# Conditioning biases on TensorE, x loaded first, unread matmuls at the start, last additions on VectorE: a transformer layer on one core

## Chip, cores, metric

One core of a Trainium2 chip runs the whole kernel. The metric is device time in microseconds (us); smaller is better. The engines are named as in the profile: PE (matmul), PEld (its weight loads), DVE (VectorE), ACT (ScalarE), POOL (GpSimd), and SP, whose queue issues most transfers.

## The reference

x has 2 batches of 1024 rows of 256 float32; `cond` has one row of 256 per batch. The six conditioning rows per batch (shift, scale and gate for attention and for the feed-forward part) come first, and everything after depends on them:

```python
ada = t_emb @ w_ada + b_ada
sh_msa, sc_msa, g_msa, sh_mlp, sc_mlp, g_mlp = jnp.split(ada, 6, axis=-1)
xn = layer_norm(logmap0(x))
xm = expmap0(xn * (1 + sc_msa) + sh_msa)
q, k, v = (_to_heads(plin(xm, w, b)) for w, b in ((w_q, b_q), (w_k, b_k), (w_v, b_v)))
scores = einsum('bhqd,bhkd->bhqk', logmap0(q), logmap0(k)) / sqrt(HD)
out_h = expmap0(einsum('bhqk,bhkd->bhqd', softmax(scores), logmap0(v)))
attn_out = plin(_from_heads(out_h), w_o, b_o)
x = mobius_add(residual, expmap0(g_msa * logmap0(attn_out)))
ff = plin(plin(expmap0(layer_norm(logmap0(x)) * (1 + sc_mlp) + sh_mlp), w_f1, b_f1), w_f2, b_f2)
x_out = x_in + mobius_add(x, expmap0(g_mlp * logmap0(ff)))
```

logmap0, expmap0 and mobius_add are row operations of a hyperbolic space: row norms, tanh, arctanh and scalings. There are 16 heads of 16 numbers.

## The kernel before, in words

The 2048 rows are 16 tiles of 128 partitions, handled in pairs of tiles (chunks 0 to 7; chunks 0 to 3 are batch 0). Each engine has its own program, a list of named jobs such as `za.3`, and the order of the jobs is written out by hand: PE_AT and ACT_AT (lines 127 to 153) hang jobs between 256 numbered exponentials ("units"), `|` standing for one value product; DVE_ORDER, POOL_ORDER and SP_ORDER (lines 154 to 173) are plain lists. HEAD is what comes ahead of unit 0. Nothing reorders jobs at run time: a waiting job holds up all behind it on its engine.

- **Loads** (lines 557 to 571, 639 to 647): x in six pieces. Pieces 0 and 2 go out on SP's queue with the transfer of cond between them, then three pieces of w_ada; pieces 1 and 3 go out on ACT's queue, then b_ada, copied to all 128 partitions (768 KB).
- **Start**: DVE takes row statistics of eight tiles (`x_stats`, line 998) and runs the row norm, an arctanh and a reciprocal root on 128x8 numbers.
- **ada.0 to ada.5** (lines 783 to 796): row pair n%3 of batch n//3 is a product of cond, broadcast over the columns, with 512 columns of w_ada. For ada.0 a product with a row of ones (line 790) puts the bias in; for ada.1 to ada.5 POOL adds b_ada later (lines 623 to 626, printed at the helper's line 1427) and raises `mods_ready`. ACT copies each pair out of PSUM (line 656).
- **Per chunk**: `u` (DVE, modulated rows), `uT` (PE transposes, line 773, copied by ACT), `za`, `zv`, `zb` (PE products with w_qkv, line 765, taken out of PSUM by DVE, line 1435), `split` (ACT squares, line 693; DVE row sums, line 1232, and factors), `parts` (DVE scales q and k, line 1427, casts to float16, line 1254, subtracts for the low parts, line 1427, and copies, lines 1258 to 1261; POOL scales the values, line 1427). SP then sends two transposing transfers each for k and q (`kT`, `qT`, lines 577, 579).
- **Folds** (`foldT`, `foldF`, `foldP`, `foldB`): weight products for the feed-forward part, on PE in HEAD and among the first units.
- **Attention**: for each unit PE computes scores (line 873) into one of three double banks, ACT takes the exponential (line 702), and PE multiplies by the values (line 889). Chunks 4 to 7 (batch 1) are prepared among the units of batch 0.
- **Layer units 0 to 3** (512 rows each): `heads`, `y`, `gy`, `mid`, `x1`, `u2`, `u2T`, `ffG`, `ffF`, `end`. Units 0 to 2 run among the exponentials; unit 3 (`last_unit`, lines 1019 to 1176) runs after the last one, on DVE and ACT in turns. Its last step is u2 = gz*b + x (DVE) plus y (tiles 0 and 1 on POOL, 2 and 3 on DVE), and two stores.

`IN_SPARE` says which PE jobs take the idle accumulator bank instead of a score bank.

## Time and profile before

| | us |
|---|---|
| median of three runs (406.4 to 408.12) | 407.9 |
| the profiled execution | 406.31 |
| its span | 404.1 |
| PE busy | 336.8 (83%) |
| DVE busy | 315.1 (78%) |
| ACT busy | 288.6 (71%) |
| POOL busy | 82.6 (20%) |

The chain of work that ended last is 37% PE, 33% DVE, 16% ACT, 8% issue and 3% DMA. Shares over the whole span say little here: the first 90 us (batch 0 is prepared), the stretch of exponentials up to about 345 us, and the last unit each have their own limit, so the views to read are the tables by stretch, the chain, and each engine's timeline with the waits behind its instructions. Times in the rows count from the start of the span; matmul ends are modelled.

### The profile page before, as it was taken

How to read it: one execution, taken by the hardware profiler on the slowest of the kernel's cores; microseconds unless marked ns; L12 is line 12 of the kernel's file. 1: busy time of each engine (PE TensorE's matmuls, PEld its weight loads, DVE VectorE, ACT ScalarE, POOL GpSimd, SP SyncE). 2: the span in 40 equal slices, each digit the busy share in tenths (PEclk: the TensorE clock that was granted, in tenths of full speed). 3: DMA queues.
4: the chain of work that ended last, by engine and by line, in shares of the span. 5: the costliest groups of instructions: out<-in, count | busy, mean ns of one | idle time of the engine just before them, and what ended most of it. 6: DMA issues, size and time to landing. Idle time of an engine off the chain costs nothing.

```text
span 404.1 us, 6381 instructions
## 1 busy us (share of the span) xinstructions
PE 336.8 (83%) x2094; PEld 127.8 (32%) x2094; DVE 315.1 (78%) x1074; ACT 288.6 (71%) x408; POOL 82.6 (20%) x208
## 2 busy tenths in 40 slices
...
GB/s 280 392 199 2 104 104 3 104 83 22 2 79 27 25 82 1 28 79 0 2 2 0 157 1 2 0 2 0 54 3 0 1 2 2 30 22 1 0 0 53
DMA packets 37920, 19.67 MB, mean 49 GB/s; under 512 B 34560, under 2 KB 34816, under 8 KB 37632
## 3 DMA queue, kind: packets, MB, share of 16 engines
...
## 4 chain that ended last, share of the span: by engine, by line
PE 37%; DVE 33%; ACT 16%; issue 8%; DMA 3%; SPq 1%; DVEq 0%; ACTq 0%
PE acc_ps L889 12%; ACT probs L702 10%; PE sc_ps L873 7%; PE sc_ps L765 6%; PE acc_ps L765 6%; DVE small L1435 5%; DVE small L1427 3%; ACT w_sb L702 3%; DVE proj L1435 3%; DVE parts L1427 3%; DVE small L1232 2%; DVE proj L1427 2%; DVE parts L1254 2%; PE sc_ps L780 2%; DMA x_sb<-in_x 2%
## 5 line engine op out<-in xcount | busy, mean ns | idle before, releaser
L702 ACT ACTIVATE probs<-sc_ps 128x1024 f32<-128x1024 f32 x192 | 183.6, 1042 | 12.9 <-PE sc_ps L873 11.8
L873 PE MATMUL sc_ps<-qT,kT 64*128 64x512 f16 x512 | 84.2, 384 | 16.3 <-ACT probs L702 11.2
L889 PE MATMUL acc_ps<-probs,v 128*17 128x512 f32 x768 | 97.2, 598 | 0.1
L702 ACT ACTIVATE w_sb<-sc_ps 128x1024 f32<-128x1024 f32 x64 | 63.6, 1043 | 8.8 <-PE sc_ps L873 8.8
L873 PEld LDWEIGHTS sc_ps<-qT,kT 64*128 64x128 f16 x512 | 20.0, 93 | 126.9 <-ACT probs L702 84.4
L1427 POOL TENSOR_TENSOR small<-small 128x4 f32<-128x4 f32 (+2 forms) x113 | 44.7, 405 | 51.6 <-DVE small L1427 31.9
L1431 POOL TENSOR_SCALAR small<-small 128x4 f32<-128x4 f32 (+3 forms) x40 | 10.4, 260 | 168.0 <-ACT proj L650 72.5
L889 PE MATMUL acc_ps<-w_sb,v 128*17 128x512 f32 x256 | 34.5, 612 | 0.0
L1435 DVE SCALAR_TENSOR_TENSOR small<-small 128x4 f32<-128x4 f32 (+3 forms) x156 | 29.8, 194 | 4.9
L889 PEld LDWEIGHTS acc_ps<-probs,v 128*17 128x17 f32 x768 | 15.6, 96 | 37.6 <-issue 28.7
L765 PE MATMUL acc_ps<-wqkv_sb,proj 128*128 128x512 f32 (+1 forms) x64 | 24.6, 522 | 1.1 <-DVE proj L1205 0.9
L780 PE MATMUL sc_ps<-qT,kT 128*128 128x512 f16 x34 | 9.8, 456 | 18.2 <-DVE lay L1435 18.2
L1427 DVE TENSOR_TENSOR small<-small 128x4 f32<-128x4 f32 (+2 forms) x128 | 21.0, 175 | 3.4
L765 PE MATMUL sc_ps<-wqkv_sb,proj 128*128 128x256 f32 (+1 forms) x64 | 21.5, 470 | 0.0
L1279 DVE STREAM_TRANSPOSE attn<-acc_ps 128x512 f32<-128x512 f32 x16 | 11.4, 712 | 11.7 <-PE acc_ps L889 11.7
L1435 DVE SCALAR_TENSOR_TENSOR proj<-acc_ps,small,bqkv_sb 128x512 f32<-128x512 f32 (+1 forms) x16 | 9.9, 642 | 11.8 <-POOL small L1432 7.7
L1427 POOL TENSOR_TENSOR v<-proj,small 128x256 f32<-128x256 f32 x8 | 9.7, 1228 | 37.3 <-DVE small L1435 37.3
L693 ACT ACTIVATE lay<-proj 128x768 f32<-128x768 f32 x8 | 6.5, 838 | 14.1 <-DVE proj L1435 14.1
L765 PEld LDWEIGHTS acc_ps<-wqkv_sb,proj 128*128 128x128 f32 x64 | 11.5, 190 | 11.9 <-issue 10.0
L933 DVE CUSTOM_DVE_ANT_0 mods<-qT 128x256 f32<-128x256 f32 x36 | 14.3, 422 | 0.8 <-DVE small L933 0.2
L765 PEld LDWEIGHTS sc_ps<-wqkv_sb,proj 128*128 128x128 f32 x64 | 11.6, 189 | 7.1 <-issue 4.2
L650 ACT ACTIVATE qT<-lay 128x256 f32<-128x256 f32 x16 | 6.5, 423 | 10.1 <-DVE lay L1435 10.1
...
## 6 DMA issues: line engine op xcount, KB each, us to landing
...
kT<-in_b_ada ACTq DMA_DIRECT2D x1, 768.0 KB, 7.1
wqkv_sb<-in_w_qkv SPq DMA_DIRECT2D x1, 768.0 KB, 13.7
...
```

The costliest lines, as they stand in the source:

```text
L702: act.activation(probs_at[kt % RING][:, 2 * (n % 2):2 * (n % 2) + 2], sc_ps[:, SLOT[n]], ACT.Exp, scale=1.0 / math.sqrt(HD)).then_inc(prob ...
L765: mm = pe.matmul(o, lhs(k), rhs(k), start=(k == 0), stop=(k == KD - 1))
L780: pe.matmul(bank, kT[:, B - 1, 0, 0:P], qT[:, B - 1, 0, 0:QW], start=True, stop=True)
L873: mm = pe.matmul(sc_ps[:, SLOT[n], j], kT[rows, b, 2 * hg + n % 2, P * kt:P * (kt + 1)], qT[rows, b, 2 * hg + n % 2, QW * qh:QW * (qh + 1) ...
L889: mm = pe.matmul(acc_ps[32 * j:32 * j + HD + 1, g % 2], v1[:, TB * b + kt, HG * hg + j], probs_at[n % RING][:, j], start=(kt == 0), stop=( ...
L933: return dve.tensor_tensor_reduce(junk, a, a, 1.0, 0.0, ALU.mult, ALU.add, total)
L1232: link(dve.tensor_reduce(ss[:, 3 * H * t:3 * H * (t + 1)], sqs[n][:, t].rearrange("p (h e) -> p h e", e=HD), AX_X, ALU.add))
L1254: his.append(mark(dve.tensor_copy(hi_parts[:, t], z_rows[:, t])))
L1279: dve.transpose(by_query, acc_ps[:, n % 2]).then_inc(bank_free[n % 2], 1)
L1427: return self.eng.tensor_tensor(o, a, b, op)
L1431: return self.eng.tensor_scalar(o, a, s1, None, op1)
L1435: return self.eng.scalar_tensor_tensor(o, a, s, b, op1, op2)
```

## The change

All six pairs of conditioning rows get their bias from a one-row product on PE; POOL's five additions, `mods_ready` and the copy of b_ada to all partitions go away (it is now one partition of 6 KB). cond moves from SP's queue to ACT's, behind x. Ahead of ada.0, PE runs 40 products of the identity that nobody reads. The last unit's four final additions are all on DVE, two tiles at a time. All five order tables and IN_SPARE are new. Two switches that stay 0 (CASTS_ON_ACT, QUERIES_ON_ACT) guard code that is not built.

```diff
+BUSY_BEFORE_Y, BUSY_BEFORE_U2T, BUSY_BEFORE_ADA = 10, 24, 40
 PE_AT = {
-    HEAD: "ada.0 ada.1 uT.0 ada.2 za.0 zv.0 zb.0 uT.1 foldT.0 ada.3 foldT.1 ada.4 foldT.2 foldT.3 za.1 zv.1"
+    HEAD: "ada.0 ada.1 ada.2 ada.3 uT.0 za.0 zv.0 zb.0 uT.1 foldT.0 ada.4 foldT.1 za.1 foldT.2 foldT.3 zv.1"
         " zb.1 foldF.0 uT.2 ada.5 za.2 zv.2 zb.2 uT.3 foldP.0",
-    1: "foldF.1", 4: "za.3", 5: "zv.3", 7: "zb.3", 9: "| |", 11: "|", 12: "|", 13: "|", 16: "| |", 19: "| |",
+    1: "foldF.1", 4: "| za.3", 6: "zv.3", 8: "zb.3 |", 10: "|", 12: "|", 14: "| |", 17: "|", 18: "|",
...
-    236: "| u2T.4 u2T.5 |", 238: "ffG.4 ffG.5", 240: "ffF.4 ffF.5", 242: "|", 243: "|", 246: "|", 247: "|",
+    233: "|", 237: "|", 239: "|", 240: "u2T.4 u2T.5", 241: "ffG.4 ffG.5 ffF.4 ffF.5", 242: "|", 246: "| |",
...
-        " split.1 foldF.0 uT.2 ada.5 uT.3 split.2",
-    1: "foldP.0 foldF.1", 7: "split.3", 22: "foldB.0", 32: "u_sq.4", 35: "split.4", 51: "u_sq.5", 56: "split.5",
+        " uT.2 ada.4 foldF.0 ada.5 uT.3",
+    1: "split.2 foldP.0 foldF.1", 8: "split.3", 21: "foldB.0", 33: "u_sq.4", 37: "split.4", 51: "u_sq.5",
...
 POOL_ORDER = (
-    "u_first.0 u_rest.0 parts.0 parts.1 parts.2 ada.1 ada.2 ada.3 ada.4 ada.5 parts.3 x_rstd.1 u_sq.4"
+    "u_first.0 u_rest.0 parts.0 parts.1 parts.2 parts.3 x_rstd.1 u_sq.4 u_sq.5 u_sq.6 mid.0 mid_tanh.0"
 SP_ORDER = (
-    "kT.0 kT.1 qT.0 qT.1 qT.2 qT.3 kT.2 kT.3 kT.4 kT.5 qT.4 qT.5 kT.6 qT.6 qT.7 kT.7 qT.8 qT.9 kT.8 kT.9"
+    "qT.0 qT.1 kT.0 kT.1 qT.2 qT.3 kT.2 kT.3 kT.4 kT.5 qT.4 qT.5 qT.6 kT.6 kT.7 qT.7 qT.8 qT.9 kT.8 kT.9"
...
-        bada_sb = k_later[:, TB * D:TB * D + 6 * D]
+        bada_sb = k_later[0:1, TB * D:TB * D + 6 * D]
...
             load_x(0)
-            sp.dma_start(cond_sb, cond_t).then_inc(ld_cond, 16)
             load_x(2)
...
-                elif kind == "last_unit":
-                    for t in range(2):
-                        pool.wait_ge(gx_ready, t + 1)
-                        pool.wait_ge(ax_ready, UT + t + 1)
-                        work.add(u2[:, t], u2[:, t], y_sb[:, t]).then_inc(out_added, 1)
-                elif kind == "ada" and n > 0:
-                    drained(pool, kind, n)
-                    pair = mods[:, n // 3, 2 * (n % 3):2 * (n % 3) + 2].rearrange("p m d -> p (m d)")
-                    work.add(pair, pair, bada_sb[:, 512 * (n % 3):512 * (n % 3 + 1)]).then_inc(mods_ready, 1)
...
-            act.dma_start(bada_sb, b_ada.partition_broadcast(P)).then_inc(ld_bada, 16)
+            act.dma_start(cond_sb, cond_t).then_inc(ld_cond, 16)
+            act.dma_start(bada_sb, b_ada.rearrange("(o n) -> o n", o=1)).then_inc(ld_bada, 16)
...
                 if kind == "ada":
+                    bank, filled = take(kind, n)
                     if n == 0:
+                        pe.wait_ge(consts, 1)
+                        for _ in range(BUSY_BEFORE_ADA):
+                            pe.matmul(bank[:, 0:D], identf[:].bitcast(F16)[:, 0:P], identf[:].bitcast(F16), start=True,
+                                      stop=True)
                         pe.wait_ge(ld_cond, 16)
                         pe.wait_ge(bias_ready, 3)
-                    bank, filled = take(kind, n)
                     part = slice(512 * (n % 3), 512 * (n % 3 + 1))
-                    if n == 0:
-                        pe.matmul(bank, one[0:1].to_broadcast([1, P]), bada_sb[0:1, part], start=True, stop=False)
+                    pe.matmul(bank, one[0:1].to_broadcast([1, P]), bada_sb[0:1, part], start=True, stop=False)
...
-                for t in range(UT):
-                    stt(u2[:, t], gz[:, t], b_[:, t:t + 1], x_sb[:, UT * n + t], ALU.mult, ALU.add
-                        ).then_inc(gx_ready, 1)
-                for t in range(2, UT):
-                    dve.wait_ge(gx_ready, t + 1)
-                    dve.wait_ge(ax_ready, UT + t + 1)
-                    ins = tt(u2[:, t], u2[:, t], y_sb[:, t], ALU.add)
-                    if t < UT - 1:
-                        mark(ins)
-                ins.then_inc(out_ready, 1)
+                for half in range(2):
+                    tiles = (2 * half, 2 * half + 1)
+                    for t in tiles:
+                        stt(u2[:, t], gz[:, t], b_[:, t:t + 1], x_sb[:, UT * n + t], ALU.mult, ALU.add
+                            ).then_inc(gx_ready, 1)
+                    for t in tiles:
+                        dve.wait_ge(gx_ready, t + 1)
+                        dve.wait_ge(ax_ready, UT + t + 1)
+                        tt(u2[:, t], u2[:, t], y_sb[:, t], ALU.add).then_inc(out_added, 1)
```

How the tables and the new code move instructions, at three places. **PE from its first instruction to zb.0.** Before (790 is the bias row of ada.0, 794 the ada products, 773 uT.0, 765 za.0, zv.0 and zb.0):

```order
L790 MATMUL sc_ps<-kT,small 128x512
L794 MATMUL sc_ps<-qT,small 128x512 x4
L773 MATMUL acc_ps<-identf,kT 128x128 x4
L794 MATMUL sc_ps<-qT,small 128x512 x2
L765 MATMUL acc_ps<-wqkv_sb,proj 128x512 x2
L765 MATMUL acc_ps<-wqkv_sb,proj 128x256 x4
L765 MATMUL sc_ps<-wqkv_sb,proj 128x512 x2
```

Now (795 the unread products, 800 bias rows, 804 ada products, 780 uT.0, 772 za.0):

```order
L795 MATMUL sc_ps<-identf 128x256 x40
L800 MATMUL sc_ps<-kT,small 128x512
L804 MATMUL sc_ps<-qT,small 128x512 x2
L800 MATMUL sc_ps<-kT,small 128x512
L804 MATMUL sc_ps<-qT,small 128x512 x2
L800 MATMUL sc_ps<-kT,small 128x512
L804 MATMUL sc_ps<-qT,small 128x512 x2
L800 MATMUL sc_ps<-kT,small 128x512
L804 MATMUL sc_ps<-qT,small 128x512 x2
L780 MATMUL acc_ps<-identf,kT 128x128 x4
L772 MATMUL acc_ps<-wqkv_sb,proj 128x512 x2
```

Four ada jobs with a bias row each now stand ahead of uT.0 where two stood, and nothing stands between uT.0 and za.0. **ACT around the first exponentials.** Before (673 and 674 copy foldF.0, 656 copies uT.2, ada.5 and uT.3, 693 is split.2, 702 the exponentials of units 0 and 1):

```order
L673 ACTIVATE fg<-sc_ps 128x384 [waits bank6_full]
L674 ACTIVATE fg<-sc_ps 128x128
L656 ACTIVATE proj<-acc_ps 128x512 [waits bank0_full]
L656 ACTIVATE mods<-sc_ps 128x512 [waits bank7_full]
L656 ACTIVATE proj<-acc_ps 128x512 [waits bank0_full]
L693 ACTIVATE lay<-proj 128x768 [waits bank0_free]
L693 ACTIVATE lay<-proj 128x768 [waits bank7_free]
L702 ACTIVATE probs<-sc_ps 128x1024 [waits scores_ready] x2
```

Now:

```order
L668 ACTIVATE fg<-sc_ps 128x384 [waits bank6_full]
L669 ACTIVATE fg<-sc_ps 128x128
L651 ACTIVATE mods<-sc_ps 128x512 [waits bank7_full]
L651 ACTIVATE proj<-acc_ps 128x512 [waits bank0_full]
L709 ACTIVATE probs<-sc_ps 128x1024 [waits scores_ready] x2
L688 ACTIVATE lay<-proj 128x768 [waits bank0_free]
L688 ACTIVATE lay<-proj 128x768 [waits bank7_free]
```

split.2 stood ahead of the first two exponentials and now stands behind them. **DVE's last instructions** (1435 and 1449 are gz*b + x, 1427 and 1441 with 128x256 the additions). Before:

```order
L1427 TENSOR_TENSOR small<-small 128x4 x3
L1431 TENSOR_SCALAR small<-small 128x4
L1015 RECIPROCAL small<-small 128x4
L1427 TENSOR_TENSOR small<-small 128x4 x2
L1435 SCALAR_TENSOR_TENSOR lay<-lay,small,x_sb 128x256 x4
L1427 TENSOR_TENSOR lay<-lay,qT 128x256 x2
```

Now:

```order
L1445 TENSOR_SCALAR small<-small 128x4
L1025 RECIPROCAL small<-small 128x4
L1441 TENSOR_TENSOR small<-small 128x4 x2
L1449 SCALAR_TENSOR_TENSOR lay<-lay,small,x_sb 128x256 x2
L1441 TENSOR_TENSOR lay<-lay,qT 128x256 x2
L1449 SCALAR_TENSOR_TENSOR lay<-lay,small,x_sb 128x256 x2
L1441 TENSOR_TENSOR lay<-lay,qT 128x256 x2
```

DVE has two additions more, and tiles 0 and 1 are complete before it turns to 2 and 3.

## Rows read from the trace of the kernel before

**Rows 1.** Busy time by stretch: span, PE, PEld, DVE, ACT, POOL, granted PE clock, DMA share, GB/s.

```profile
76.00:80.00 4.00, 3.34 (x22) 0.59 (x22) 3.59 (x13) 4.00 (x5) 0.00 (x0) 0.73 0.82 157
100.00:150.00 50.00, 48.09 (x317) 15.55 (x315) 37.24 (x90) 44.83 (x56) 2.39 (x6) 1.00 0.22 43
```

**Rows 2.** Timeline of DVE, 5 to 30 us: start, us, instruction, [idle before <- releaser].

```profile
8.44 1.41 DVE L998 BATCH_NORM_STATS2 small<-x_sb 128x6 f32<-128x256 f32 x4 [2.03 <-DMA x_sb<-in_x]
...
25.56 0.74 DVE L1435 SCALAR_TENSOR_TENSOR proj<-acc_ps,small,bqkv_sb 128x512 f32<-128x512 f32 x1
...
28.58 0.75 DVE L1435 SCALAR_TENSOR_TENSOR proj<-sc_ps,small,bqkv_sb 128x512 f32<-128x512 f32 x1 [0.84 <-PE sc_ps L765]
```

**Rows 3.** Transfers issued in the first microseconds: count, KB each, median us to landing.

```profile
kT<-in_b_ada ACTq DMA_DIRECT2D x1, 768.0 KB, 7.1
```

**Rows 4.** Chain that ended last, its first transfer: start, us, what.

```profile
1.65 6.77 DMA x_sb<-in_x
```

**Rows 5.** Timeline of PE, 10 to 22 us.

```profile
10.62 2.04 PE L790 MATMUL sc_ps<-kT,small 1*128 1x512 f32 x2 [10.62 <-POOL kT L602]
12.60 5.58 PE L794 MATMUL sc_ps<-qT,small 128*128 128x512 f32 x8
...
21.43 1.88 PE L794 MATMUL sc_ps<-qT,small 128*128 128x512 f32 x4
```

**Rows 6.** Costliest groups, the unread matmuls before: count, busy us, mean ns.

```profile
L780 PE MATMUL sc_ps<-qT,kT 128*128 128x512 f16 x34 | 9.8, 456 | 18.2 <-DVE lay L1435 18.2
```

**Rows 7.** Timeline of POOL, 62 to 73 us.

```profile
65.01 7.49 POOL L1427 TENSOR_TENSOR mods<-mods,kT 128x512 f32<-128x512 f32 x5
```

**Rows 8.** Timeline of DVE, end of parts.1, then of parts.2.

```profile
49.82 1.28 DVE L1427 TENSOR_TENSOR parts<-proj,parts 128x512 f16<-128x512 f32 x2
...
51.77 1.52 DVE L1435 SCALAR_TENSOR_TENSOR proj<-acc_ps,small,bqkv_sb 128x512 f32<-128x512 f32 x3
...
65.25 3.43 DVE L1427 TENSOR_TENSOR parts<-proj,parts 128x512 f16<-128x512 f32 x2
...
72.56 0.74 DVE L1435 SCALAR_TENSOR_TENSOR proj<-acc_ps,small,bqkv_sb 128x512 f32<-128x512 f32 x1
73.23 1.52 DVE L1435 SCALAR_TENSOR_TENSOR proj<-sc_ps,small,bqkv_sb 128x256 f32<-128x256 f32 x3
```

**Rows 9.** Timeline of ACT, 57 to 86 us.

```profile
57.27 0.84 ACT L693 ACTIVATE lay<-proj 128x768 f32<-128x768 f32 x1 [1.90 <-DVE proj L1435]
58.02 1.92 ACT L702 ACTIVATE probs<-sc_ps 128x1024 f32<-128x1024 f32 x2
...
74.12 1.58 ACT L693 ACTIVATE lay<-proj 128x768 f32<-128x768 f32 x2 [4.00 <-DVE proj L1435]
75.60 4.66 ACT L702 ACTIVATE probs<-sc_ps 128x1024 f32<-128x1024 f32 x5
81.46 1.02 ACT L702 ACTIVATE probs<-sc_ps 128x1024 f32<-128x1024 f32 x1 [1.20 <-PE sc_ps L873]
```

**Rows 10.** Timeline of PE, 56 to 83 us.

```profile
56.83 0.61 PE L873 MATMUL sc_ps<-qT,kT 64*128 64x512 f16 x4 [0.97 <-DMA qT<-parts]
...
68.28 1.98 PE L765 MATMUL sc_ps<-wqkv_sb,proj 128*128 128x512 f32 x4
...
81.34 1.05 PE L889 MATMUL acc_ps<-probs,v 128*17 128x512 f32 x8
```

**Rows 11.** Timeline of all engines, end of the exponentials, then the last additions.

```profile
343.33 0.23 POOL L1431 TENSOR_SCALAR small<-small 128x4 f32<-128x4 f32 x1
...
344.89 0.21 ACT L747 ACTIVATE small<-small 128x4 f32<-128x4 f32 x1
...
398.37 2.61 DVE L1435 SCALAR_TENSOR_TENSOR lay<-lay,small,x_sb 128x256 f32<-128x256 f32 x4
398.95 1.74 POOL L1427 TENSOR_TENSOR lay<-lay,qT 128x256 f32<-128x256 f32 x2 [51.22 <-DVE lay L1435]
...
401.67 0.33 SPq L587 DMA_DIRECT2D out_x<-lay  x1
```

More of the change, by code:

```diff
@@ L146 @@
 ACT_AT = {
-    HEAD: "ada.0 ada.1 u_first.0 uT.0 ada.2 u_rest.0 split.0 uT.1 foldT.0 foldT.1 ada.3 ada.4 foldT.2 foldT.3"
[4 rows of a table removed]
+    HEAD: "ada.0 ada.1 u_first.0 uT.0 u_rest.0 split.0 uT.1 foldT.0 foldT.1 foldT.2 foldT.3 ada.2 ada.3 split.1"
[4 rows of a table added]
     255: "end_tanh.2 last_unit.3",
@@ L226 @@
 IN_SPARE = frozenset(words(
-    "ada.0 ada.1 ada.3 ada.4 ada.5 ffF.1 ffF.2 ffF.4 ffG.2 ffG.4 foldB.0 foldF.1 foldT.2 uT.0 uT.1 uT.4"
-    " uT.5 uT.6 uT.7 y.0 y.4 za.0 za.2 za.3 za.4 za.5 za.6 za.7 zb.0 zb.5 zb.6 zv.0 zv.1"))
+    "ada.0 ada.1 ada.2 ada.4 ada.5 ffF.0 ffF.2 ffF.5 ffG.4 foldF.0 foldF.1 foldT.1 foldT.3 u2T.2 u2T.3"
+    " u2T.7 uT.1 uT.2 uT.5 uT.6 y.2 y.4 y.7 y.8 za.2 za.3 za.4 za.5 za.6 za.7 zb.0 zb.4 zb.6 zv.1"))
 def bank_plan():
```

63 lines of the change are left out of this document (42 added, 21 removed), and 43 rows, old and new, of tables (ACT_AT, DVE_ORDER, PE_AT, POOL_ORDER).

## The prediction, made before the changed kernel ran

> **What bounds the kernel now.** I read the busy time by stretch first, then the chain, then each engine's timeline where the chain runs. There are three regimes.
>
> Up to about 90 us, batch 0 is prepared, and VectorE is hardly ever idle. The reader is to see its few holes: 2.03 us in which it waits for a piece of x, and 0.84 us in which it waits for PE's product zb.0 [rows 2]. The piece it waits for is the one at which the chain begins: issued at 1.65 us, landed 6.77 us later [rows 4], while b_ada, spread to all partitions, moves 768 KB beside it [rows 3].
>
> The costliest spot is no hole. In chunk 1 DVE needs 51.77 - 49.82 = 1.95 us from the first subtraction of `parts` to the next chunk's za. In chunk 2 the same instructions need 72.56 - 65.25 = 7.31 us [rows 8]. What differs is POOL: from 65.01 to 72.50 it runs the five bias additions back to back [rows 7]. ACT then waits 4.00 us for DVE ahead of split.3 [rows 9], PE runs dry behind ACT, and the granted clock of 76 to 80 us is 0.73 [rows 1].
>
> From there to 345 us the exponentials run, PE and ACT both nearly full: 48.09 and 44.83 of 50 us [rows 1]. DVE is not the limit there. After that, the last unit is one chain of DVE and ACT.
>
> **The change part by part.**
>
> *POOL's additions go.* DVE gets back 7.31 - 1.95 = 5.36 us in parts.2. What is late next is PE's zb.3, which ends at 68.28 + 1.98 = 70.26 [rows 10]. In the new order a value product (1.05) and one more pair of scores (half of 0.61) stand ahead of it [rows 10], and PE comes 2.7 us earlier to that stretch (next item): 70.26 + 1.05 + 0.3 - 2.7 = 68.9. DVE takes zb.3 out in 0.75 [rows 2], so it is done at 69.7; before, at 73.23 + 1.52 = 74.75 [rows 8]. I take **5.1**. Bounds: 2.4 if PE isn't earlier (72.3), 5.36 if PE isn't met at all.
>
> *x first, b_ada small.* At most DVE's wait of 2.03 goes [rows 2]. At least nothing is gained, if the piece is late for its own length; I take 2.0, since the 768 KB leave the same engines [rows 3]. With ada.2 out from between uT.0 and za.0, most of the wait for zb.0 goes too: 2.7 in all. The Trainium skill ("DMA: Bandwidth & Descriptors", "Issuing engines are not separate DMA queues") says that transfers of all queues interleave on the same engines and another queue saves only issue time. By that, moving cond alone would be worth little and the missing 768 KB nearly all.
>
> *But split.2 now stands behind exponentials 0 and 1 on ACT.* The scores of unit 0 wait for the turned q of chunk 1 (0.97 us at 56.83 [rows 10]). That arrives 2.7 earlier, so the scores are there at 56.83 + 0.61 - 2.7 = 54.7. Two exponentials (1.92) and two squares (0.84 each) end at 58.3; before, the second square ended at 57.27 + 0.84 = 58.1 [rows 9]. So DVE, which waits for those squares, gets **nothing** of the 2.7 behind split.2. Bounds: a loss of 0.2, a gain of 2.7. What stays is that two exponentials and foldF.1 on PE come earlier, which the 68.9 above uses.
>
> *Unit 8 now runs ahead of split.3*, in time that ACT spent waiting: one exponential, 4.66 / 5 = **0.9** [rows 9]. Bounds 0 and 0.9.
>
> *The clock.* With no such wait PE shouldn't run dry at 73 to 76 us, and the stretch at 0.73 [rows 1] should stay at the 2.4 GHz level. Its visible price is ACT's wait of 1.20 us for scores at 81.46 [rows 9]. I take **1.2**; bounds 0 and 1.2.
>
> *Bias rows on PE.* Five more, each two pieces. At the early rate a piece is 2.04 / 2 = 1.02 us; later pieces of the same width are 1.88 / 4 = 0.47 [rows 5]. So a bias row costs 0.9 to 2.0. Three of the five lie ahead of uT.0, beside DVE's row norm. Two lie in the full stretch, 1.9 in all, but ada.2 and ada.3 (1.88 each) leave that stretch: PE has 1.9 less to do there. Counted as **0**, because DVE sets the pace up to split.2; if that cover were gone, it would be a gain of 1.9.
>
> *Four ada jobs ahead of uT.0.* Four times 1.88 plus three bias rows of 0.94 is 10.3 us at the later rate (the first bias row can run before w_ada lands). Begun near 10 they end near 20.5. DVE is busy with the remaining rows of u until 25.56 - 2.0 = 23.5 [rows 2], and za.0 needs uT.0, a copy and 1.9. So at most half a microsecond is late: **0**, given the later rate.
>
> *Unread matmuls.* 40 of half the width of the old ones: 40 x 0.456 / 2 = 9.1 us [rows 6]. PE did nothing before 10.62 [rows 5], so they cost **0** if begun early; without that cover, up to 9.1.
>
> *Last additions.* DVE needs 401.67 - 398.37 = 3.30 us to the last store, with its four long instructions stretched to 2.61 / 4 = 0.65 beside POOL [rows 11]. Alone, one of this width takes (1.52 - 0.74) / 2 = 0.39 [rows 8]. Eight of them are 3.1, a gain of **0.2**; at 0.65 each it would be a loss of 1.9.
>
> *The middle.* u2T.4 moves from unit 236 to 240, 4 x 0.93 = 3.7 us nearer to the end. The last step of unit 2's norm ends at 343.56 and ACT's tanh starts at 344.89 [rows 11]: 1.3 to spare. ffG.4 to ffF.5 no longer have two units between them, which gives 1.9 back. **-0.5**. Bounds: -3.7, and +2, since PE is idle 1.9 in 50 us [rows 1] and another order may find some of that.
>
> Sum: 5.1 + 0.9 + 1.2 + 0.2 - 0.5 = 6.9. Against the profiled execution (406.31) that is 399.4, against the median (407.9) 401.0, since that execution lies 1.6 below the median. I give **400.0**. A difference under 0.5%, 2 us, can't be told from none here.
>
> **Rivals.**
>
> *A, more (397.3).* The 2.7 of the start get through split.2 after all, if the q of chunk 1 lands earlier than I think. For it: SP's order for chunk 1 still begins with q. Against: the ACT order is fixed, and units 0 and 1 stand first.
>
> *B, the middle takes it back (403.7).* PE and ACT are both full there. The feed-forward products stand closer together, three score banks last ACT three units, and unit 2's end comes the whole 3.7 late. For it: the two full engines. Against: every job keeps its own work, and the start gives both engines a lead.
>
> *C, no change (407.2).* The slow subtractions and copies of parts.2 are not POOL's doing; then 5.1, 0.9 and 1.2 are gone. Against: the slow instructions begin and end with POOL's five. The Trainium skill ("SBUF — State Buffer", "Who interferes with whom") says why: VectorE with two inputs in SBUF, or copying in its fast modes, and GpSimd reading SBUF exclude each other for a whole instruction. That fits the rows and speaks against C.
>
> *D, slower (412.5).* PE stays at its 1.2 GHz level through all four ada jobs, because it idles between the unread matmuls and w_ada's arrival. Then 24 pieces of 1.02 us, from 10 on, end at 34.5, and uT.0, which was done by 21.43 [rows 5], is 13.1 late: 406.3 + 13.1 - 6.9. It decides from a mean piece of 0.76 upwards (uT.0 at 28.3). For it: the eight pieces at 12.60 took 5.58 / 8 = 0.70 each [rows 5], in the slower rate at first. Against: these came after ten idle microseconds. The Trainium skill ("TensorE: Matmul & The Clock Gate", Part 1) has the low level as the default that activity lifts and idleness brings back; so the unread matmuls help only if the gap behind them is short.
>
> **How the numbers follow.** Forecast 0.60, A 0.12, B 0.17, C 0.06, D 0.05. Faster 0.60 + 0.12 + 0.17 = 0.89, same 0.06, slower 0.05. The range 396.0 to 404.5 takes in A and B with a microsecond beyond each, for the bounds of the middle (+2, -3.7), and leaves out C, D and some edges.
>
> **What would show it.** DVE's wait for x gone and u beginning some 2 us earlier; split.2's row sums at nearly the old time, behind a wait for ACT; about 2 us from parts.2's first subtraction to za.3; ACT's wait ahead of split.3 under 1.5 us and no stretch with a granted clock under 1 from 70 to 90 us; unit 8's exponential some 6 us earlier. I would be wrong if parts.2 still needs over 4 us, if uT.0 comes after 22 us, or if the last exponential ends less than 4 us earlier although the first part holds.

## The result and the profile after

Over the runs of the comparison the changed kernel takes 400.85 us (400.59 to 402.33) against 407.86 before: ratio 0.9843, 95% interval 0.9809 to 0.9877. Forecast were 400.0 and, for the profiled execution, 399.4; that one took 400.6, its span is 398.8 (before 404.1). A second set of runs (kernel 8 below) gave 0.9848 (0.9824 to 0.9873). In the profiled spans the change is worth 5.3 us, in the medians 7.0, because the execution profiled before lies 1.5 under its median; the interval of the ratio, some 5.0 to 7.8 us, holds both. The ratios here and below leave out executions over 1.5% longer than the fastest of the same kernel, among them one of five of kernel 9 (406.0 us) and two of twelve of kernel 11 (409.1 and 412.2).

The timeline of PE after the change: start, us, instruction, [idle before <- releaser]. 800 are bias rows, 804 ada products, 780 uT.0, 883 the scores of unit 0, 772 zb.3.

```profile
8.78 1.12 PE L800 MATMUL sc_ps<-kT,small 1*128 1x512 f32 x2
9.83 1.98 PE L804 MATMUL sc_ps<-qT,small 128*128 128x512 f32 x4
...
20.54 0.60 PE L780 MATMUL acc_ps<-identf,kT 128*128 128x128 f32 x4
...
55.68 0.61 PE L883 MATMUL sc_ps<-qT,kT 64*128 64x512 f16 x4 [0.29 <-issue]
...
68.31 1.98 PE L772 MATMUL sc_ps<-wqkv_sb,proj 128*128 128x512 f32 x4
...
86.19 0.39 PE L883 MATMUL sc_ps<-qT,kT 64*128 64x512 f16 x2 [1.56 <-DMA kT<-parts]
```

Four ada jobs follow each other in steps of 2.97 us (1.05 for the bias row, 1.92 for the products) and uT.0 stands right behind the last, 0.4 us earlier than before. From there to the scores of unit 0 PE waits 0.78 us (ahead of za.0, for the copy of uT.0) and 0.29. zb.3 ends at 70.29, where it ended before [rows 10].

DVE in the same execution (1008 statistics of x, 1449 takes products out of PSUM, 1238 row sums of split.2 and split.3, 1441 with 128x512 the subtractions of parts.2):

```profile
5.02 2.71 DVE L1008 BATCH_NORM_STATS2 small<-x_sb 128x6 f32<-128x256 f32 x8 [5.02 <-DMA x_sb<-in_x]
...
27.43 0.75 DVE L1449 SCALAR_TENSOR_TENSOR proj<-sc_ps,small,bqkv_sb 128x512 f32<-128x512 f32 x1 [0.84 <-PE sc_ps L772]
...
58.88 1.94 DVE L1238 TENSOR_REDUCE small<-lay 128x48 f32<-128x768 f32 x2 [2.64 <-ACT lay L688]
...
66.91 1.28 DVE L1441 TENSOR_TENSOR parts<-proj,parts 128x512 f16<-128x512 f32 x2
...
69.52 1.56 DVE L1449 SCALAR_TENSOR_TENSOR proj<-sc_ps,small,bqkv_sb 128x256 f32<-128x256 f32 x3
...
71.36 1.94 DVE L1238 TENSOR_REDUCE small<-lay 128x48 f32<-128x768 f32 x2 [0.28 <-ACT lay L688]
```

The wait of 2.03 us for x is gone [rows 2] and u starts at 17.10 in place of 19.22. But zb.0 leaves at 27.43, only 1.15 earlier, still behind a wait of 0.84. parts.2 takes 68.86 - 66.91 = 1.95 us from its first subtraction to za.3, as parts.1 does, where it took 7.31 [rows 8]. zb.3 is out at 71.08 in place of 74.75: 3.7 us.

ACT (709 exponentials, 688 squares of split.3, 754 the tanh behind the last exponential, as in [rows 11]):

```profile
56.11 1.94 ACT L709 ACTIVATE probs<-sc_ps 128x1024 f32<-128x1024 f32 x2 [1.94 <-PE sc_ps L883]
...
70.41 1.58 ACT L688 ACTIVATE lay<-proj 128x768 f32<-128x768 f32 x2 [0.27 <-DVE proj L1449]
71.90 4.66 ACT L709 ACTIVATE probs<-sc_ps 128x1024 f32<-128x1024 f32 x5
...
340.00 0.22 ACT L754 ACTIVATE small<-small 128x4 f32<-128x4 f32 x1
```

The table by stretch, for the four microseconds that ran at a granted clock of 0.73 [rows 1]:

```profile
76.00:80.00 4.00, 4.00 (x36) 0.66 (x28) 3.86 (x8) 4.00 (x5) 2.42 (x2) 1.00 0.02 4
```

ACT waits 0.27 us ahead of split.3 where it waited 4.00 [rows 9], unit 8 starts at 69.12 in place of 75.60 and unit 9 at 71.90, and the granted clock is 1.00, the 2.4 GHz level, in every stretch from 70 to 90 us. The tanh comes 4.9 earlier than before [rows 11]. Last, the end, all engines:

```profile
393.31 0.88 DVE L1449 SCALAR_TENSOR_TENSOR lay<-lay,small,x_sb 128x256 f32<-128x256 f32 x2
...
396.35 0.33 SPq L590 DMA_DIRECT2D out_x<-lay  x1
```

From the first of these to the last store is 3.04 us, before 3.30 [rows 11].

### The profile page after: what moved, and what is told of

The parts are those of the page before. It is cut to its first block, busy times and chain, and to the rows that moved or that the text cites. A ratio compares the mean times of both kernels' runs of the same rounds, so it can differ in the third digit from the quotient of the medians.

```text
span 398.8 us, 6475 instructions
## 1 busy us (share of the span) xinstructions
PE 347.8 (87%) x2144; PEld 134.2 (34%) x2144; DVE 310.2 (78%) x1076; ACT 288.2 (72%) x408; POOL 75.6 (19%) x201
## 3 DMA queue, kind: packets, MB, share of 16 engines
q10 hardware_dynamic: 1154, 1.72, 1.4%
## 4 chain that ended last, share of the span: by engine, by line
PE 43%; DVE 23%; ACT 22%; issue 9%; POOL 1%; DVEq 0%; POOLq 0%; ACTq 0%
ACT probs L709 15%; PE acc_ps L899 8%; PE acc_ps L772 8%; PE sc_ps L772 7%; ACT w_sb L709 6%; PE sc_ps L883 6%; DVE small L1449 3%; PE sc_ps L804 3%; DVE small L1441 3%; DVE proj L1449 2%; PE sc_ps L795 2%; PE sc_ps L827 2%; PE sc_ps L787 2%; DVE qT L1449 2%; PE sc_ps L800 2%
## 5 line engine op out<-in xcount | busy, mean ns | idle before, releaser
L899 PE MATMUL acc_ps<-probs,v 128*17 128x512 f32 x768 | 98.2, 597 | 0.6 <-ACT probs L709 0.2
L1441 POOL TENSOR_TENSOR small<-small 128x4 f32<-128x4 f32 (+2 forms) x113 | 45.5, 412 | 58.8 <-DVE small L1441 33.1
L899 PE MATMUL acc_ps<-w_sb,v 128*17 128x512 f32 x256 | 33.6, 597 | 0.5 <-ACT w_sb L709 0.5
L1025 DVE RECIPROCAL small<-small 128x4 f32<-128x4 f32 x8 | 1.4, 171 | 17.7 <-POOL small L1445 17.6
```

What stands on the lines that cost most here:

```text
L899: mm = pe.matmul(acc_ps[32 * j:32 * j + HD + 1, g % 2], v1[:, TB * b + kt, HG * hg + j], probs_at[n % RING][:, j], start=(kt == 0), stop=( ...
L1441: return self.eng.tensor_tensor(o, a, b, op)
```

## The experiments

Kernels 1 and 2 are edits of the kernel before, 3 to 7, 11 and 12 of the changed one; 8 is the changed one again, 9 is an edit of 7 and 10 of 9. Ratios are to the kernel before, timed beside them. Four points of each profile tell most: when PE starts uT.0, when it starts the scores of unit 0, when DVE starts the row sums of split.3, and the span.

| kernel | ratio (95%) | uT.0 | scores 0 | sums of split.3 | span | span less sums |
|---|---|---|---|---|---|---|
| before | 1 | 20.94 | 56.83 | 75.06 | 404.1 | 329.0 |
| changed | 0.9843 (0.9809 to 0.9877) | 20.54 | 55.68 | 71.36 | 398.8 | 327.4 |
| 1 bias rows alone | 1.0018 (0.9996 to 1.0041) | 21.57 | 61.26 | 75.39 | 405.0 | 329.6 |
| 2 additions late | 0.9907 (0.9884 to 0.9931) | 21.25 | 58.81 | 72.95 | 402.1 | 329.2 |
| 3 no unread matmuls | 0.9950 (0.9931 to 0.9969) | 25.79 | 60.97 | 76.64 | 404.6 | 328.0 |
| 4 old orders | 0.9989 (0.9972 to 1.0007) | 18.81 | 61.45 | 75.58 | 404.8 | 329.2 |
| 5 no rows 4, 5 | 0.9863 (0.9829 to 0.9898) | 20.13 | 55.31 | 70.98 | 398.6 | 327.6 |
| 6 no rows 1 to 3 | 0.9809 (0.9786 to 0.9832) | 18.72 | 53.99 | 69.66 | 396.6 | 326.9 |
| 7 additions late, new orders | 0.9906 (0.9881 to 0.9931) | 18.80 | 55.66 | 71.33 | 402.3 | 331.0 |
| 8 changed, again | 0.9848 (0.9824 to 0.9873) | 20.72 | 55.85 | 71.52 | 398.8 | 327.3 |
| 9 additions in DVE's hole | 0.9816 (0.9790 to 0.9842) | 19.05 | 54.33 | 69.99 | 397.7 | 327.7 |
| 10 the same, holes filled | 0.9844 (0.9816 to 0.9873) | 19.50 | 54.57 | 70.24 | 398.4 | 328.2 |
| 11 loads as before | 0.9968 (0.9941 to 0.9996) | 24.45 | 59.59 | 75.26 | 403.1 | 327.8 |
| 12 split.2 first | 0.9855 (0.9827 to 0.9882) | 20.44 | 55.61 | 70.92 | 399.2 | 328.3 |

The last column is the key. With the orders of before it is 329.0 to 329.6, with the new ones 326.9 to 328.3 (but for kernel 7). So most of what the edits do is done by the time split.3 can begin: 3.7 of the 5.3 us between the two profiles, and 1.6 behind it.

### 1. Bias rows alone

```diff
-                    if n == 0:
-                        pe.matmul(bank, one[0:1].to_broadcast([1, P]), bada_sb[0:1, part], start=True, stop=False)
+                    pe.matmul(bank, one[0:1].to_broadcast([1, P]), bada_sb[0:1, part], start=True, stop=False)
...
-                elif kind == "ada" and n > 0:
...
-                    work.add(pair, pair, bada_sb[:, 512 * (n % 3):512 * (n % 3 + 1)]).then_inc(mods_ready, 1)
```

> The kernel before with only one part of the change: the bias of all six row pairs is added by one-row matmuls on PE, POOL's five additions and the waits on them are gone; every order, the 768 KB load of b_ada and the order of the loads stay as before. Theory (POOL's additions slowed parts.2, and PE is the second bound of the stretch behind uT.0): parts.2 again takes about 2 us from its first subtraction to za.3, but the four bias rows that now stand in PE's full stretch, at 1.25 us each by the trace after the change, put 5 us on PE, so that zb.3 is done on PE near 75 us in place of 70.3 and leaves DVE near 76: no gain, 0 to 1.5 us slower than before (about 408 to 409). Rival (POOL's additions are all there is to the gain, bias rows cost nothing): 4 to 5 us faster, about 403.

Measured: 407.59 us, no gain. DVE (1419 the subtractions, 1427 takes za.3, zv.3 and zb.3 out):

```profile
70.19 1.28 DVE L1419 TENSOR_TENSOR parts<-proj,parts 128x512 f16<-128x512 f32 x2
...
72.14 0.74 DVE L1427 SCALAR_TENSOR_TENSOR proj<-acc_ps,small,bqkv_sb 128x512 f32<-128x512 f32 x1
...
74.73 0.75 DVE L1427 SCALAR_TENSOR_TENSOR proj<-sc_ps,small,bqkv_sb 128x512 f32<-128x512 f32 x1 [1.07 <-PE sc_ps L761]
```

POOL's additions are gone and parts.2 is short again (1.95 us), but DVE then waits for PE's zb.3, which ends at 74.68 in place of 70.26 [rows 10]. The 5.36 us that DVE got back are taken by the bias rows on PE: that of ada.1 ahead of uT.0 (21.57 in place of 20.94) and four behind it, of which each takes 1.05 us and not the 1.25 of the expectation. By itself this part of the change is worth nothing; the rival is out.

### 2. The additions late

```diff
                 elif kind == "ada" and n > 0:
+                    if n == 1:
+                        pool.wait_ge(parts_ready, 3)
                     drained(pool, kind, n)
```

> The kernel before with one wait more: POOL begins its five bias additions only when parts.2 is done on DVE. Theory (the additions and DVE's copies and subtractions slow each other): parts.2 takes about 2 us from its first subtraction to za.3 in place of 7.3, zb.3 leaves DVE near 71 in place of 74.8, exponential 8 starts about 4.6 earlier, and the time is 3.5 to 4.6 us under before, 403 to 404; the additions then run beside exponentials and parts.3, which may be slowed by a few microseconds without moving the exponentials. Rival (the slow instructions are not POOL's doing): parts.2 stays at 7 us, no difference.

Measured: 403.58 us, 3.2 under the kernel before's 406.75. DVE from parts.2's first subtraction to za.3:

```profile
67.25 1.28 DVE L1429 TENSOR_TENSOR parts<-proj,parts 128x512 f16<-128x512 f32 x2
...
69.19 0.74 DVE L1437 SCALAR_TENSOR_TENSOR proj<-acc_ps,small,bqkv_sb 128x512 f32<-128x512 f32 x1
```

POOL's additions in the same profile:

```profile
69.35 6.20 POOL L1429 TENSOR_TENSOR mods<-mods,kT 128x512 f32<-128x512 f32 x5 [2.31 <-DVE parts L1263]
```

1.94 us, with PE's work untouched: the slow instructions of parts.2 are POOL's doing. The additions too are shorter, 6.20 us in place of 7.49 [rows 7]. This profile's start is 2.0 later than that of before (51.82 against 49.82 at parts.1's first subtraction), so its zb.3 at 73.03 stands for 71.0, and its sums of split.3 are 4.1 us earlier than before with an equal start, not 2.1. The edit stands behind this stretch and has no part in the late start. The first ada pieces give 0.3 us of it (6.21 / 8 = 0.78 us each against 0.70 [rows 5]). The rest is the clock, which fell behind PE's wait of 2.25 us for the first rows of u: from 20 to 24 us it is 0.66, and ada.2 takes 3.15 us in place of 1.88 [rows 5]. In the profile before it held (1.00) behind a wait of 2.76 us at the same place. PE of kernel 2, ada.2:

```profile
22.15 3.15 PE L796 MATMUL sc_ps<-qT,small 128*128 128x512 f32 x4
```

### 3. No unread matmuls

```diff
-BUSY_BEFORE_Y, BUSY_BEFORE_U2T, BUSY_BEFORE_ADA = 10, 24, 40
+BUSY_BEFORE_Y, BUSY_BEFORE_U2T, BUSY_BEFORE_ADA = 10, 24, 0
```

> The changed kernel without the 40 unread matmuls ahead of ada.0. Theory (they bring the clock up for the ada pieces, and PE is the bound from uT.0 on): the ada pieces begin in the slower rate, uT.0 comes about 2 us later (22.6 in place of 20.5), everything on PE up to exponential 0 moves with it, and the time is 1.5 to 2.5 us over that of the changed kernel, about 403. Rival (PE has room there, or w_ada's arrival sets the ada jobs): within 0.5 us of the changed kernel, 401.

Measured: 405.56 us. The theory had the sign and half the size: the ratio is 0.0107 over the changed kernel's, 4.3 us. PE:

```profile
10.60 3.78 PE L804 MATMUL sc_ps<-qT,small 128*128 128x512 f32 x4
...
19.96 1.12 PE L800 MATMUL sc_ps<-kT,small 1*128 1x512 f32 x2
```

ada.0 and ada.1 run at 3.78 / 4 = 0.95 us a piece, twice the 0.48 of the changed kernel: PE's 1.2 GHz level. uT.0 is 5.25 us late, and the sums of split.3 are 5.28 late. Nothing between absorbs any of it. (The profiled execution, 406.6, is one of the two longest of twelve; the ratio's 4.3 us are the better measure of the whole.)

### 4. The old orders

PE_AT, ACT_AT, DVE_ORDER, SP_ORDER and IN_SPARE of before in the changed kernel, here the head of PE:

```diff
-    HEAD: "ada.0 ada.1 ada.2 ada.3 uT.0 za.0 zv.0 zb.0 uT.1 foldT.0 ada.4 foldT.1 za.1 foldT.2 foldT.3 zv.1"
+    HEAD: "ada.0 ada.1 uT.0 ada.2 za.0 zv.0 zb.0 uT.1 foldT.0 ada.3 foldT.1 ada.4 foldT.2 foldT.3 za.1 zv.1"
```

> The changed kernel with the orders of before on PE, ACT, DVE and SP and the bank table of before (POOL's order stays the changed one). Theory (with bias rows on PE the orders must put the ada jobs ahead of uT.0): ada.0 and ada.1 alone stand ahead of uT.0, which comes at about 14.5 if x allows it, four ada jobs of 3 us each stand in PE's full stretch, so zb.3 is done on PE only about 2 us earlier to 1 us later than before, and the time is 405 to 408, so the moved tables are worth 4 us or more of the change. Rival (removing POOL's additions is what counts, the orders are worth little): about 401 to 402.

Measured: 406.51 us, nearly all of the gain gone. PE (780 uT.0, 800 and 804 ada.2, 772 za.0):

```profile
18.81 1.12 PE L780 MATMUL acc_ps<-identf,kT 128*128 128x128 f32 x4 [4.28 <-DVE kT L1449]
19.85 2.07 PE L800 MATMUL sc_ps<-kT,small 1*128 1x512 f32 x2
...
25.15 3.61 PE L772 MATMUL acc_ps<-wqkv_sb,proj 128*128 128x512 f32 x12
```

The table by stretch, with the columns of [rows 1]:

```profile
20.00:24.00 4.00, 4.00 (x5) 1.46 (x6) 3.50 (x9) 0.56 (x1) 1.45 (x3) 0.50 0.89 294
```

uT.0 is early, but PE has waited 4.28 us for it, the granted clock is 0.50 (the 1.2 GHz level), and ada.2 with its bias row takes 25.15 - 19.85 = 5.3 us at that rate ahead of za.0. With three more ada jobs and their bias rows behind, the scores of unit 0 come at 61.45, 5.8 late. Half of that is the low clock: uT.0 and ada.2 with its bias row take 25.15 - 18.81 = 6.3 us here and 24.97 - 21.57 = 3.4 in kernel 1, which has the same head and runs it at the high level. So the old order costs in two ways, by the ada jobs in the full stretch and by the wait for u that it leaves on PE; which of the five tables does the rest was not separated. Bias rows on PE need the new order, and the new order needs the early loads (kernel 11).

### 5 and 6. Which bias rows cost

```diff
-                    pe.matmul(bank, one[0:1].to_broadcast([1, P]), bada_sb[0:1, part], start=True, stop=False)
+                    if n < 4:
+                        pe.matmul(bank, one[0:1].to_broadcast([1, P]), bada_sb[0:1, part], start=True, stop=False)
```

and in kernel 6 `if n not in (1, 2, 3)`.

> The changed kernel without the bias rows of ada.4 and ada.5, the two that stand in PE's full stretch behind uT.0 (their bias is left out, so these two pairs of modulation rows lack it). Theory: between 27.4 and 56 us VectorE has no wait, and the scores of unit 0 start 5.06 us after the end of parts.1 on VectorE, in the changed kernel as in the kernel before, so 2.1 us less on PE there bring nothing: within 0.5 us of the changed kernel. Rival (PE, which shows no gap from 20.5 to 55.4 us, sets the end of that stretch): the scores of unit 0 come up to 2.1 us earlier, and the time falls by as much.

> The changed kernel without the bias rows of ada.1 to ada.3, the three ahead of uT.0 (their bias is left out, so these pairs of modulation rows lack it). Theory: PE's last ada job ahead of uT.0 ends 3 us earlier, uT.0 then starts when VectorE has the first rows of u, at 18.8 us in place of 20.5, VectorE's three waits for za.0, zv.0 and zb.0 (0.45, 0.99, 0.84) shrink, and everything behind comes 1.7 us earlier: about 1.7 us under the changed kernel. Rival (the ada jobs ahead of uT.0 are covered by VectorE's row norm, as the prediction had it): no difference.

Measured: 400.91 and 399.73 us; the changed kernel beside them 401.43. PE of kernel 5 at the scores of unit 0:

```profile
55.31 0.61 PE L884 MATMUL sc_ps<-qT,kT 64*128 64x512 f16 x4 [1.01 <-DMA qT<-parts]
```

PE of kernel 6, uT.0 and the scores:

```profile
18.72 0.66 PE L780 MATMUL acc_ps<-identf,kT 128*128 128x128 f32 x4 [1.22 <-DVE kT L1450]
...
53.99 0.61 PE L884 MATMUL sc_ps<-qT,kT 64*128 64x512 f16 x4 [0.35 <-DMA qT<-parts]
```

Without rows 4 and 5 PE is 2.1 us sooner through its stretch and waits for them twice, 1.59 us ahead of uT.3 and 1.01 here: DVE sets that pace, and the scores start about 5 us after parts.1 as always. (The 0.4 us that this profile is ahead are there before the first missing row: its uT.0 is at 20.13.) Without rows 1 to 3 uT.0 starts 1.8 earlier, and 1.7 of it is left at the scores and at split.3. So the three rows ahead of uT.0 cost 1.7 us, in the profiles as in the medians (399.73 against 401.43), and the two behind it nothing that shows.

### 7. The additions late, in the new orders

```diff
     "u_first.0 u_rest.0 parts.0 parts.1 parts.2 ada.1 ada.2 ada.3 ada.4 ada.5 parts.3 ..."
...
+                elif kind == "ada":
+                    if n == 1:
+                        pool.wait_ge(parts_ready, 3)
+                        pool.wait_ge(ld_bada, 32)
...
+                    work.add(pair, pair, bada_all[:, 512 * (n % 3):512 * (n % 3 + 1)]).then_inc(mods_ready, 1)
...
-                    pe.matmul(bank, one[0:1].to_broadcast([1, P]), bada_sb[0:1, part], start=True, stop=False)
+                    if n == 0:
+                        pe.matmul(bank, one[0:1].to_broadcast([1, P]), bada_sb[0:1, part], start=True, stop=False)
...
+                    if n == 1:
+                        act.dma_start(bada_all, b_ada.partition_broadcast(P)).then_inc(ld_bada, 16)
```

> The changed kernel with the bias of ada.1 to ada.5 added on POOL again, held back until parts.2 is done on VectorE; only ada.0 keeps its bias row, and b_ada is spread to all partitions by a transfer that ScalarE issues behind its copy of ada.1. Theory: PE is rid of five bias rows, so the start gains the 1.7 us of the kernel without rows 1 to 3, and POOL's additions, which then run beside za.3 to split.3, cost nothing: about 1.7 us under the changed kernel. Rival: the late transfer of 768 KB or POOL's additions slow VectorE or the turned parts of chunk 2 and 3, and the gain is lost: no difference or slower.

Measured: 403.96 us, 2.5 over the changed kernel beside it. A miss for the theory, for two reasons. DVE around split.3 (1257 row sums, 1464, 1465 and 1460 its small steps):

```profile
71.33 1.94 DVE L1257 TENSOR_REDUCE small<-lay 128x48 f32<-128x768 f32 x2 [0.28 <-ACT lay L703]
...
73.60 0.88 DVE L1464 TENSOR_SCALAR small<-small 128x102 f32<-128x102 f32 x1
74.51 1.20 DVE L1465 TENSOR_SCALAR small<-small 128x102 int32<-128x102 int32 x1
75.75 1.24 DVE L1460 TENSOR_TENSOR small<-small 128x102 f32<-128x102 f32 x1
```

POOL's additions:

```profile
70.64 6.22 POOL L1460 TENSOR_TENSOR mods<-mods,kT 128x512 f32<-128x512 f32 x5
```

The row sums take 1.94 beside the additions, as without them; the next steps take 0.88, 1.20 and 1.24 in place of 0.21, 0.22 and 0.27. split.3 is 2.6 us longer, and PE waits 4.04 for the turned keys of chunk 3 where it waited 1.56. This is the jam of parts.2 in another place. The late transfer of 768 KB, the other half of the rival, is not to blame: kernel 9 has it too. And the start's gain went as well: za.0 and zv.0, ahead of which PE had idled (0.30, 1.25 and 0.78 us), ran slowly, 5.38 us for twelve pieces that took 3.68 in the changed kernel. PE:

```profile
20.23 5.38 PE L787 MATMUL acc_ps<-wqkv_sb,proj 128*128 128x512 f32 x12 [0.78 <-ACT proj L664]
```

The table by stretch:

```profile
20.00:24.00 4.00, 3.77 (x7) 1.93 (x8) 4.00 (x10) 2.88 (x13) 1.44 (x3) 0.62 1.01 415
```

Kernel 6 had such holes too (0.91, 1.22 and 0.78) and stayed at 1.00.

### 9 and 10. The additions in DVE's hole, and PE's holes filled

Kernel 9 against kernel 7:

```diff
-    "u_first.0 u_rest.0 parts.0 parts.1 parts.2 ada.1 ada.2 ada.3 ada.4 ada.5 parts.3 ..."
+    "u_first.0 u_rest.0 parts.0 parts.1 ada.1 ada.2 ada.3 ada.4 ada.5 parts.2 parts.3 ..."
...
-                        pool.wait_ge(parts_ready, 3)
+                        pool.wait_ge(parts_ready, 2)
```

and in kernel 10 also:

```diff
+BUSY_BEFORE_UT, BUSY_BEFORE_ZA = 9, 5
...
+                    if n == 0:
+                        unread(bank, BUSY_BEFORE_UT)
                     pe.wait_ge(u_ready, CH * (n + 1))
```

> The kernel with the late POOL additions (bias row for ada.0 alone) with one thing moved: POOL begins the additions of ada.1 to ada.5 when parts.1 is done on VectorE (near 49 to 50.6 us), ahead of its own part of parts.2, and not when parts.2 is done. VectorE then does additions with a PSUM operand, the row statistics of x and waits 2.6 us for the squares of split.2. Theory (POOL's additions cost VectorE only where they meet its operations on SBUF alone: the small steps of split.3 took 0.88, 1.20 and 1.24 us beside them in place of 0.21, 0.21 and 0.27): the small steps of split.3 are back at 0.2 to 0.3 us, POOL is done near 58, and if the granted clock holds through za.0 the start comes 1.7 us earlier: about 1.7 us under the changed kernel, 399.5; if the clock falls there as in the kernel with the late additions, no difference. Rival (any POOL work in that stretch slows the path): slower than the changed kernel by 1 us or more.

> The same kernel with 9 unread matmuls ahead of PE's wait for the first rows of u (1.25 us idle) and 5 ahead of its wait for the copy of uT.0 (0.78 us idle). Theory: the clock fell to a mean of 0.62 from 20 to 24 us in the kernel with the late additions because PE had idled three times from 13.5 to 20.2; with the holes filled the three products of chunk 0 take 0.46 us a piece, za.0 to zb.0 come 1.7 us earlier than in the changed kernel, and the time is 1.7 us under it: about 399.5, and steadier than without them. Rival (the unread matmuls end late or the holes did not matter): no difference to the kernel without them.

Measured: 399.5 and 400.2 us. DVE of kernel 9 (1024 statistics of x for batch 1, 1468 takes zb.2 out of PSUM, 1257 row sums of split.2):

```profile
50.61 2.70 DVE L1024 BATCH_NORM_STATS2 small<-x_sb 128x6 f32<-128x256 f32 x8
...
53.88 0.75 DVE L1468 SCALAR_TENSOR_TENSOR proj<-sc_ps,small,bqkv_sb 128x512 f32<-128x512 f32 x1
57.52 1.94 DVE L1257 TENSOR_REDUCE small<-lay 128x48 f32<-128x768 f32 x2 [2.89 <-ACT lay L703]
```

POOL's additions:

```profile
50.98 6.23 POOL L1460 TENSOR_TENSOR mods<-mods,kT 128x512 f32<-128x512 f32 x5
```

POOL works from 49.33 (two steps on b_ada come first, 1.69 us) to 57.21, and no step of DVE is longer for it: the two sorts that it meets, operations with an operand in PSUM and statistics, take what they took in the changed kernel (0.75 for zb.2, 2.70 for the eight). The scores come 1.35 earlier than in the changed kernel, the span is 1.1 shorter. The interval (0.9790 to 0.9842) overlaps those of the changed kernel (0.9809 to 0.9877 and 0.9824 to 0.9873), so a gain of about a microsecond is shown by the profiles and only made likely by the times.

Filling PE's holes added nothing, and says little: in kernel 9's profile the clock had held behind them, so there was nothing to win back. In kernel 10 the 40 unread products ended at 7.47, the bias row waited for POOL until 8.83, and the ada products behind that hole fell to a granted clock of 0.67. PE:

```profile
8.83 1.09 PE L822 MATMUL sc_ps<-kT,small 1*128 1x512 f32 x2 [1.37 <-POOL kT L607]
```

The table by stretch:

```profile
12.00:16.00 4.00, 4.00 (x8) 1.65 (x7) 3.39 (x22) 1.20 (x2) 0.00 (x0) 0.67 1.04 375
```

It cost little only because PE would have waited for u anyway.

### 11. The loads as before

```diff
             load_x(0)
+            sp.dma_start(cond_sb, cond_t).then_inc(ld_cond, 16)
             load_x(2)
...
-            act.dma_start(cond_sb, cond_t).then_inc(ld_cond, 16)
-            act.dma_start(bada_sb, b_ada.rearrange("(o n) -> o n", o=1)).then_inc(ld_bada, 16)
+            act.dma_start(bada_sb, b_ada.partition_broadcast(P)).then_inc(ld_bada, 16)
```

> The changed kernel with the loads at the start as before: cond again on SP ahead of the third piece of x, b_ada again spread to all partitions (768 KB), of which PE's bias rows read one row. Theory: VectorE waits about 2 us for x again, and POOL's two additions on b_ada, for which ada.0 waits, come near 10.5 in place of 8.8, so uT.0 starts 1.7 to 2 us later (22.4) and the time is 1.5 to 2 us over the changed kernel; if the clock falls in the hole ahead of ada.0, up to 4. Rival (the prediction's: what the start gains is lost behind split.2 anyway): within 0.5 us of the changed kernel.

Measured: 405.74 us; 0.0125 of ratio, 5 us, over the changed kernel. DVE at the third piece of x:

```profile
8.74 1.40 DVE L1008 BATCH_NORM_STATS2 small<-x_sb 128x6 f32<-128x256 f32 x4 [2.42 <-DMA x_sb<-in_x]
```

PE at its first bias row and its first products:

```profile
11.07 1.09 PE L800 MATMUL sc_ps<-kT,small 1*128 1x512 f32 x2 [2.93 <-POOL kT L606]
12.09 3.27 PE L804 MATMUL sc_ps<-qT,small 128*128 128x512 f32 x4
```

The old wait for x is back (2.42), but the larger harm is on PE: its first bias row waits 2.93 us behind the unread products for POOL's additions on b_ada, the clock falls (0.58 from 12 to 16 us), and uT.0 is 3.9 late: 2.3 for the later first bias row (11.07 against 8.78), 1.6 for the slower pieces behind it. The rival, that the start's gain is lost anyway, is out. What x alone is worth was not separated from b_ada, so the rule that the prediction took from the Trainium skill ("DMA: Bandwidth & Descriptors", "Issuing engines are not separate DMA queues": another queue saves only issue time) stays untested.

### 12. split.2 first on ACT

```diff
-        " uT.2 ada.4 foldF.0 ada.5 uT.3",
-    1: "split.2 foldP.0 foldF.1", ...
+        " uT.2 ada.4 foldF.0 ada.5 uT.3 split.2",
+    1: "foldP.0 foldF.1", ...
```

> The changed kernel with split.2 again ahead of exponentials 0 and 1 on ScalarE. Theory (PE has no gap from the scores of unit 0 to zb.3, and its zb.3 at 70.3 is the limit): VectorE gets the sums of split.2 about 1.7 us earlier and loses them again as a wait for zb.3, exponentials 0 and 1 come 1.6 us later: within 0.5 us of the changed kernel, or up to 0.7 slower. Rival (the prediction's: the order on ScalarE keeps the lead of the start from VectorE): 1 to 1.7 us faster.

Measured: 400.5 us, no difference. DVE, from the row sums of split.2 to zb.3:

```profile
56.06 2.02 DVE L1238 TENSOR_REDUCE small<-lay 128x48 f32<-128x768 f32 x2
...
67.81 0.88 DVE L1449 SCALAR_TENSOR_TENSOR proj<-sc_ps,small,bqkv_sb 128x256 f32<-128x256 f32 x2 [0.96 <-PE sc_ps L772]
70.26 0.75 DVE L1449 SCALAR_TENSOR_TENSOR proj<-sc_ps,small,bqkv_sb 128x512 f32<-128x512 f32 x1 [1.58 <-PE sc_ps L772]
```

The sums of split.2 come 2.8 us earlier, and DVE loses all of it in two waits for PE: zb.3 is out at 71.01 in place of 71.08. In the changed kernel PE, not the order on ACT, sets zb.3; the rival is out.

## Why the prediction was right, and where not

The time came out 0.85 over the forecast, and the mechanism is the one named. Kernel 2 shows POOL's doing (against C), split.2's factors begin 1.7 us later than before (60.86 against 59.20), not earlier (against A), and uT.0 comes at 20.54 (against D). Rival B's 3.7 us did not come, but a part of them did (last item). Of the signs that were named all came but one: split.2's row sums begin 1.7 later than before (58.88 against 57.15), not at nearly the old time; kernel 12 shows that this costs nothing.

- **POOL's additions, 5.1: measured 3.7.** parts.2 shrank as said. What failed is the step "PE comes 2.7 us earlier to that stretch": the scores of unit 0 are 1.15 earlier. With 1.15 its own sum gives 70.26 + 1.05 + 0.3 - 1.15 = 70.5; measured 70.29.
- **The four ada jobs and the bias rows, 0 and 0: 1.7 together.** The end near 20.5 was right. What failed is the cover, "DVE is busy with the remaining rows of u": za.0 is nearly covered (0.45 us of waiting), but zv.0 and zb.0 follow it at PE's pace of 1.72 and DVE waits 0.99 and 0.84 more. PE sets the start, DVE the pace from zb.0 to the scores. Kernels 5 and 6 price the rows at 0 behind uT.0 and 1.7 ahead of it; kernel 1 shows that four rows in the full stretch, in the old order, eat the whole gain.
- **x first, 2.7 but lost behind split.2: lost, but not there.** 1.15 of the 2.7 ever came. Kernel 12 puts split.2 first and gains nothing, since PE has no hole from the scores of unit 0 to zb.3.
- **"Nothing of the 2.7", read as: the loads don't matter here, is wrong.** Kernel 11 loses 4.3 us of span without them, since ada.0 waits for b_ada too, and PE's clock falls in that wait, which the forecast did not have.
- **Unread matmuls, cost 0: right.** They took 7.3 us (9.1 were estimated); POOL was done with b_ada at 8.3 and the first bias row began at 8.78, so they cost half a microsecond at most. Their worth is rival D's mechanism: without them 4.3 us go. D's size (all jobs at the low level, uT.0 13.1 late) was too large: in kernel 3 the pieces were fast from 19.96 us on, and uT.0 was 5.25 late.
- **Behind split.3: 0.9 + 1.2 + 0.2 - 0.5 = 1.8; measured 1.6** (329.0 - 327.4), with two terms that came about otherwise than said. Unit 8 ahead of split.3 gives 0.9 as said (unit 9 is 4.6 earlier, zb.3 3.7), the end 0.26. The clock's term was ACT's wait of 1.20 ahead of unit 13. That gain came: unit 14 starts 6.3 earlier (82.76 before, 76.42 after), 1.7 more than unit 9. But the step from this wait to the end of the exponentials failed: half of the 1.7 is lost again by unit 25, 5.3 earlier, since PE then waits 1.56 us for the turned keys of chunk 3 (86.19 above). Kernel 2, with the orders of before and no fall of the clock there, shows the same: units 9, 14 and 30 are 1.7, 3.2 and 2.1 earlier than before, so of 1.5 it keeps 0.4. The middle's -0.5 is right in its number alone: the lead grows by 0.9 from unit 30 to unit 232, for which the forecast had no term, and then falls by 1.5. The step that failed there is that putting ffG.4 to ffF.5 together "gives 1.9 back": PE computes no scores from 318.96 to 325.57, ACT waits 4.20 us for those of unit 242, and by unit 244 the lead is 4.8. That is rival B's mechanism at less than half its price. ACT, unit 232 before, then units 232 and 242 after:

```profile
317.28 4.70 ACT L702 ACTIVATE probs<-sc_ps 128x1024 f32<-128x1024 f32 x5
```

```profile
310.94 5.64 ACT L709 ACTIVATE probs<-sc_ps 128x1024 f32<-128x1024 f32 x6
...
326.00 1.02 ACT L709 ACTIVATE probs<-sc_ps 128x1024 f32<-128x1024 f32 x1 [4.20 <-PE sc_ps L883]
```

So 3.7 + 1.6 = 5.3 us in the spans, where 6.9 were forecast; POOL's term is nearly the whole difference. That the median came so near is in part luck: the profiled execution before lay 1.5 under its median, that of the changed kernel only 0.25, and no term of the forecast had this difference.

What stays open: how much of the seven microseconds between the medians is the clock at the start. With the same head the scores of unit 0 come at 56.83 in the profile before and at 58.81 in kernel 2, where the clock fell. The 29 executions of the kernel before beside kernels 1 to 4 take 405.4 to 408.4 us, 12 of them over 407.5; the profiled one (406.31) is of the shorter kind, three of the four of the comparison (407.8 to 408.1) are of the longer. That the longer ones are those in which the clock fell is not shown. The worth of the new tables behind split.3, of cond's move and of the last additions is read from the two profiles alone.
